# Score stacks ordered place-major: one stack copy writes 16 partitions six apart instead of 16 neighbours

## The chip, the cores and the metric

One core of one Trainium2 chip runs the whole kernel. The metric is the device time of one execution in microseconds (us). Three timed runs of the kernel before gave 610.03 us as median (609.68 to 610.89).

## What is computed

A decoder layer over 8 sequences of 256 tokens with 256 features, all float32: windowed self-attention with 16 heads, causal cross-attention with 16 heads, and a layer of 8 experts with 2 chosen for each token, each followed by a layer norm. Cut to what the change touches:

```
q, k, v = split heads of (x @ Wqkv.T + bqkv)            # 16 heads of 16 places each
scores = einsum('bhid,bhjd->bhij', q, k) / sqrt(16)     # a sum over the 16 places in the head
scores = where(window or causal mask, scores, -inf)
probs = softmax(scores);  y = probs @ v
x = layernorm(x + y @ Wo.T + bo)
# the cross-attention has the same form, with relu on q, k and v
# then top-2 of 8 experts, relu(x @ wi[e]) @ wo[e], and a last layernorm
```

## The kernel before

**Units.** The attention is done in 16 units, one for each layer and sequence (`UNITS`: self-attention "s" and cross-attention "c", interleaved). A table (`PLAN`) gives each segment of a unit a slot, and every engine walks through its own segments in the order of the slots, so that each engine's order is fixed when the program is built. Unit k has 12 score jobs "N" (scores with queries on partitions, from which VectorE, called DVE in the profile, takes the row maxima, L966) and 12 score jobs "T" (the same scores with keys on partitions, which ScalarE, ACT, turns into exponentials, L785). The jobs of one unit are interleaved with those of the next on TensorE (PE).

**Split products.** The scores are float32 in accuracy, yet multiplied in bf16. The projections of q and of k are each split into three bf16 parts (L726, L917, L918, and on GpSimd for the cross-attention's k), in the tiles `parts["q"]` and `parts["k"]`. A score is then the sum of six products of parts, those that `Q_SLOTS = (0, 1, 0, 1, 2, 0)` and `K_SLOTS = (0, 0, 1, 1, 0, 2)` pair up. To do all six in one matmul, the parts are laid below each other along the partitions: a stack has 6 products times 16 places = 96 rows (`KR`), so that one matmul per head contracts 96 rows (L546).

**Stack copies.** A projection has its features on 128 partitions: place in the head times 8, plus half the head's number. The stack needs 16 partitions (the place) with all 16 heads along the row, 8 KB. The engines can't move data across partitions in this way, so `stack_side` issues DMAs from SyncE (SP) at L410: for each unit and side, six copies (one for each product), each of one part, from 128 source partitions of 1 KB to 16 destination partitions of 8 KB, 128 KB in 128 pieces of 1 KB. Product i goes to rows 16 i to 16 i + 15. There are 16 units x 2 sides x 6 = 192 such copies. The six issues of one side stand one behind the other in SP's queue, behind a wait for the split (`split`).

The first score job of a unit waits until both sides have landed (L554, L555):

```
if j == 0:
    ...
    pe.wait_ge(stacked["q"][k % PAIRS], SIDE * (k // PAIRS + 1))
    pe.wait_ge(stacked["k"][k % PAIRS], SIDE * (k // PAIRS + 1))
```

Before the T jobs, three more rows come under the q stack (`MR`): the row maxima, again in three parts. DVE makes them (segment MP, L974 to L977), PE turns them (MT, L575), ACT copies them to `mT` (L768), and a DMA puts the rows at 96 to 98, issued by ACT at L771 for units 0 to 11 and by SP at L428 for the others. Rows 96 to 98 of the k stack are ones (L421). The first T job waits for the rows of maxima (`m_rows`, L582).

**Around it.** There are four pairs of stacks, which share one tile, `arena`. After the attention the same memory takes the experts' weights (1 MB `wi` and 1 MB `wo` each, ACT at L851 and L852); the first of them comes while the last units of the attention are still at work. All other loads (x, context, weights, the residual input at L843) are issued on ACT's and SP's queues between the segments. The expert stage follows (L673, L688, L695 on PE), with the last layer norm behind it.

Of the kernel before, what the change touches and what calls it, by code (L numbers as in the profile page):

```python
# [14 lines left out]
H, HD, WIN = 16, 16, 64  # L15
# [5 lines left out]
Q_SLOTS = (0, 1, 0, 1, 2, 0)  # L21
K_SLOTS = (0, 0, 1, 1, 0, 2)
SIDE = len(Q_SLOTS) * 16
KR = 6 * HD
MR = 3
KEYS0 = {"s": 192, "c": 256}
JOBS = 3 * G
# [25 lines left out]
PAIRS = 4  # L53
# [139 lines left out]
def attention_and_experts(nc: bass.Bass, a, out):  # L193
    with ExitStack() as ctx:
        def sb(name, shape, dt=F32):
            return ctx.enter_context(nc.sbuf_tensor(name, shape, dt))
# [41 lines left out]
        parts = {k: sb(f"parts_{k}", [P, 2, 3, C, T], BF16) for k in "qk"}  # L238
        PAIR_U = H * T
        arena = sb("arena", [P, PAIRS * PAIR_U])  # L240
        stack = {}
# [115 lines left out]
        def emptied(eng, name, k):  # L357

            b, n = WORK_TURN[name, k]
            eng.wait_ge(work_free[b], n + 1)  # L360
# [5 lines left out]
        def last_t(eng, k):  # L366

            eng.wait_ge(byk_full[(JOBS - 1) % 2], (JOBS * k + JOBS - 1) // 2 + 1)

        def rows_of_maxima(k):  # L370

            return mT[0:MR * H, k % 2, :]
# [15 lines left out]
        def _(sp):  # L388
# [16 lines left out]
            def stack_side(side, k):  # L405
                if k >= PAIRS:
                    last_t(sp, k - PAIRS)
                sp.wait_ge(split[side], k + 1)
                for i, part in enumerate(Q_SLOTS if side == "q" else K_SLOTS):
                    sp.dma_start(stack[side, k % PAIRS][i * HD:(i + 1) * HD, :, :], parts[side][:, k % 2, part, :, :])\  # L410
                        .then_inc(stacked[side][k % PAIRS], 16)

            def side_q(k, n, layer, b):
                stack_side("q", k)

            def side_k(k, n, layer, b):
                stack_side("k", k)
                if k < PAIRS:
                    if k == 0:
                        sp.wait_ge(pool_cols, 1)  # L420
                    sp.dma_start(stack["k", k][KR:KR + MR, :, :].rearrange("p h t -> p (h t)").rearrange("p (a b) -> p a b", b=P),  # L421
                                 onesb[0:MR, :].unsqueeze(1).broadcast_to([MR, H * T // P, P])).then_inc(ones_in[k], 16)

            def MT(k, n, layer, b):
                if k < ROWS_BY_ACT:
                    return
                emptied(sp, "MT", k)
                sp.dma_start(stack["q", k % PAIRS][KR:KR + MR, :, :], rows_of_maxima(k)).then_inc(m_rows[k % 2], 16)  # L428

# [48 lines left out]
        def _(pe):  # L478
# [60 lines left out]
            def bank_scores(bank, mask, heads, w, at, emit_pair):  # L539

                mw = mask.shape[2]
                nc.tensor.matmul(bank[:, 0:heads * w].rearrange("p (h t) -> p h t", t=w)[:, :, at:at + mw], identb[:, :],  # L542
                                 mask[:, :, :].broadcast_to([P, heads, mw]), start=True, stop=False, skip_group_check=True)
                for i in range(heads):
                    lhsT, rhs = emit_pair(i)
                    last = nc.tensor.matmul(bank[:, i * w:(i + 1) * w], lhsT, rhs, start=False, stop=(i == heads - 1), skip_group_check=True)  # L546
                return last

            def N(k, j, layer, b):
# [10 lines left out]
                if i == 0:  # L560
                    h0 = 4 * g
                    last = bank_scores(bank, mq0[layer], 4, P, 0, lambda h: (q[0:KR, h0 + h, 0:P], ks[0:KR, h0 + h, 0:P]))
                else:
                    h0, w = 4 * g + 2 * (i - 1), KEYS0[layer]
                    last = bank_scores(bank, mq1[layer], 2, w, w - mq1[layer].shape[2],
                                       lambda h: (q[0:KR, h0 + h, P:T], ks[0:KR, h0 + h, T - w:T]))
                last.then_inc(nat_full[job % 2], 1)
# [11 lines left out]
            def T_(k, j, layer, b):  # L579
# [9 lines left out]
                if i < 2:  # L589
                    h0, w = 4 * g + 2 * i, KEYS0[layer]  # L590
                    last = bank_scores(bank, mk0[layer], 2, w, 0, lambda h: (ks[0:KR + MR, h0 + h, 0:P], q[0:KR + MR, h0 + h, 0:w]))
                else:
                    h0 = 4 * g
                    last = bank_scores(bank, mk1[layer], 4, P, 0, lambda h: (ks[0:KR + MR, h0 + h, P:T], q[0:KR + MR, h0 + h, P:T]))
                last.then_inc(byk_full[job % 2], 1)
# [776 lines left out]
```

## Time and profile before

| what | us |
|---|---|
| median of three timed runs | 610.03 |
| lowest and highest of them | 609.68, 610.89 |
| span of the profiled execution, first to last instruction | 609.4 |
| PE busy in the span | 513.7 |
| DVE busy | 339.5 |
| ACT busy | 212.1 |
| GpSimd (POOL) busy | 146.9 |

The span is all that is shown of the profiled execution's own time; the timed runs lie 0.3 to 1.5 us above it, for what stands ahead of the first and behind the last instruction. The profile's chain of waits, followed back from the last instruction, names PE for the most of it: the expert stage is work of PE from end to end. In the attention, PE is busy between about 60% and 100% of most stretches of 5 us, with idle gaps of 0.5 to 13.6 us whose releasers differ.

### The profile page before, as it was taken

The page shows a single profiled execution, that of the slowest core. Times are in us where ns is not written, and L with a number is a line of the kernel's source. Part 1 is how long each engine was busy: PE and PEld are TensorE (multiplying, and loading weights), DVE is VectorE, ACT ScalarE, POOL GpSimd, SP SyncE. Part 2 cuts the span into 40 slices and gives each one's busy share as a digit, 9 for nine tenths or more (in the row PEclk, how much of TensorE's full clock was granted, in tenths as well). Part 3 has the DMA queues.
Part 4 walks back from the last instruction along what each step waited for, and adds up shares of the span by engine and source line. Part 5 has one row for each costly group of instructions (what it writes and reads, how often), then busy time and mean ns, then how long its engine had stood idle before and what let it go on. Part 6 is the DMA issues. An engine that isn't in the chain of part 4 may idle for free. (4 is left out here: it accounts for less than half of the span.)

```text
span 609.4 us, 12698 instructions
## 1 busy us (share of the span) xinstructions
PE 513.7 (84%) x5028; PEld 398.8 (65%) x5028; DVE 339.5 (56%) x937; ACT 212.1 (35%) x474; POOL 146.9 (24%) x160
## 2 busy tenths in 40 slices
PE   5188597969889999999998978798987999999970
PEld 4056475647666666666676655477777888888860
DVE  3456465555666777777767967775365121333214
ACT  2004244224434544544545535353521110213003
POOL 4000021002002102102122167200213764323440
PEclk9678898889989999999999999799999999999995
DMA  5989927594594694594566584555658734799214
GB/s 164 118 103 150 128 65 123 77 117 53 71 122 98 80 131 97 81 133 95 78 84 135 79 124 141 112 180 170 193 202 263 235 45 55 202 280 299 33 16 146
DMA packets 69383, 77.38 MB, mean 127 GB/s; under 512 B 24095, under 2 KB 62622, under 8 KB 66253
## 3 DMA queue, kind: packets, MB, share of 16 engines
q1 hardware_dynamic: 52456, 37.77, 42.6%
q10 hardware_dynamic: 10724, 33.51, 16.6%
q0 software_dynamic: 6144, 5.29, 5.2%
q8 instruction: 40, 0.66, 0.5%
q14 instruction: 19, 0.15, 0.1%
HBM read 38.74 MB, written 13.74 MB: 86 GB/s over the span
## 5 line engine op out<-in xcount | busy, mean ns | idle before, releaser
L966 DVE TENSOR_REDUCE negm<-nat 128x4 f32<-128x512 f32 (+2 forms) x192 | 120.1, 642 | 86.9 <-PE nat L546 84.6
L785 ACT ACTIVATE probs<-byk 128x512 f32<-128x512 f32 (+1 forms) x192 | 105.6, 563 | 114.8 <-PE byk L546 100.5
L546 PE MATMUL nat<-arena 96*128 96x128 bf16 (+2 forms) x512 | 74.5, 250 | 0.0
L546 PE MATMUL byk<-arena 99*128 99x128 bf16 (+2 forms) x512 | 72.2, 243 | 0.0
L546 PEld LDWEIGHTS nat<-arena 96*128 96x128 bf16 x512 | 47.3, 102 | 16.8 <-issue 3.5
L546 PEld LDWEIGHTS byk<-arena 99*128 99x128 bf16 x512 | 45.8, 99 | 17.8 <-issue 1.3
L542 PE MATMUL nat<-window_q,identb 128*128 128x384 bf16 (+1 forms) x96 | 36.4, 380 | 20.1 <-DMA arena<-parts_k 13.6
L1240 POOL TENSOR_TENSOR resk<-fk,parts_k 128x512 f32<-128x512 f32 x8 | 9.3, 1159 | 158.3 <-ACT fk L726 106.6
L542 PE MATMUL byk<-window_k,identb 128*128 128x384 bf16 (+1 forms) x96 | 34.3, 358 | 11.3 <-DMA arena<-mT 10.6
L673 PE MATMUL work<-woT,arena 128*128 128x160 f32 x256 | 40.2, 312 | 3.1 <-issue 2.5
L673 PEld LDWEIGHTS work<-woT,arena 128*128 128x128 f32 x256 | 36.7, 197 | 5.1 <-issue 4.4
L673 PE MATMUL work<-yn_T,arena 128*128 128x160 f32 x256 | 38.9, 305 | 0.8
L542 PE MATMUL nat<-causal_q,identb 128*128 128x256 bf16 (+1 forms) x96 | 30.6, 319 | 9.3 <-DVE negm L966 5.0
L673 PEld LDWEIGHTS work<-yn_T,arena 128*128 128x128 f32 x256 | 35.2, 190 | 2.6 <-issue 2.0
L1249 POOL TENSOR_TENSOR xres<-xres,rows 128x512 f32<-128x512 f32 x8 | 10.2, 1269 | 107.7 <-DMA xres<-in_x 107.7
L1280 POOL DMA_INDIRECT expert_x<-xres,put x32 | 32.2, 1007 | 12.6 <-issue 7.8
L492 PE MATMUL work<-xT,ws 128*128 128x256 f32 x112 | 29.8, 419 | 5.7 <-DMA xT<-in_x_T 5.7
L542 PE MATMUL byk<-causal_k,identb 128*128 128x256 bf16 (+1 forms) x96 | 30.3, 315 | 3.7 <-ACT probs L785 3.6
L726 ACT ACTIVATE parts_q<-work,bias 128x256 bf16<-128x256 f32 x32 | 13.4, 473 | 52.4 <-PE work L492 52.4
L688 PE MATMUL work<-arena,ws 128*128 128x256 f32 x128 | 29.5, 383 | 0.2
L688 PE MATMUL work<-arena,xT 128*128 128x256 f32 x128 | 29.3, 382 | 0.2
L492 PEld LDWEIGHTS work<-xT,ws 128*128 128x128 f32 x112 | 22.9, 213 | 9.1 <-issue 5.6
(189 smaller groups left out, 884.7 us busy)
## 6 DMA issues: line engine op xcount, KB each, us to landing
arena<-parts_q SPq DMA_DIRECT2D x96, 128.0 KB, 4.8
arena<-parts_k SPq DMA_DIRECT2D x96, 128.0 KB, 5.3
arena<-in_ffn_wi ACTq DMA_DIRECT2D x12, 1024.0 KB, 5.5
arena<-in_ffn_wo ACTq DMA_DIRECT2D x12, 1024.0 KB, 8.8
expert_x<-ranked ACTq DMA_DIRECT2D x4, 650.0 KB, 4.9
xres<-in_x ACTq DMA_DIRECT2D x8, 256.0 KB, 6.1
token_y<-xres SPq DMA_DIRECT2D x8, 256.0 KB, 5.2
xres<-token_y SPq DMA_DIRECT2D x8, 256.0 KB, 3.2
```

The lines of the kernel that those rows point to most:

```text
L492: last = nc.tensor.matmul(bank[:, m * T:(m + 1) * T], w[:, c, m0 + m * P:m0 + (m + 1) * P], tokens[:, c, :], start=(c == 0), stop=(c == C ...
L542: nc.tensor.matmul(bank[:, 0:heads * w].rearrange("p (h t) -> p h t", t=w)[:, :, at:at + mw], identb[:, :], mask[:, :, :].broadcast_to([P, ...
L546: last = nc.tensor.matmul(bank[:, i * w:(i + 1) * w], lhsT, rhs, start=False, stop=(i == heads - 1), skip_group_check=True)
L673: mm = nc.tensor.matmul(bank[:, i * CAP:(i + 1) * CAP], wi[e % WSLOTS][:, c, f * P:(f + 1) * P], xeT[x % 2][:, c, :], start=(c == 0), stop ...
L688: mm = nc.tensor.matmul(bank[:, 0:D], hT[x % 2][:, f, 0:P], wo[e % WSLOTS][:, f, :], start=(f == 0), stop=(f == FC - 1), skip_group_check= ...
L726: last = nc.scalar.activation(dst[:, m, :], bank[:, m * T:(m + 1) * T], func, bias=bias[:, first + m:first + m + 1])
L785: nc.scalar.activation(dst, src, ACT.Exp, scale=0.25).then_inc(exp_ready, 1)
L966: V.tensor_reduce(dst, src, AX, ALU.max, negate=True).then_inc(nat_free[job % 2], 1)
L1240: link(g_.tensor_tensor(resk[:, :, :], fk[:, :, :], p[0], ALU.subtract))
L1249: g_.tensor_tensor(x_b, x_b, bo.unsqueeze(1).broadcast_to([P, QT, D]), ALU.add).then_inc(xb_ready, 1)
L1280: pool.indirect_dma_start(out=x_dram, out_offset=bass.IndirectOffsetOnAxis(ap=put[:, col:col + 1], axis=0), in_=xres[:, tile, :], in_offse ...
```

## The change

The rows of a stack are ordered differently. Before, product i and place p stood in row 16 i + p. Now they stand in row 6 p + i, so that the copy of product i writes rows i, i + 6, ..., i + 90. The q and the k stack are changed alike, so each matmul sums the same 96 products in another order of its rows. Which copies there are, their number, sizes, source and order, the rows 96 to 98, and every other instruction stay: each engine's list of instructions is the same as before, row for row, but for the destination of these 192 copies.

```diff
@@ -21,7 +21,8 @@
 Q_SLOTS = (0, 1, 0, 1, 2, 0)
 K_SLOTS = (0, 0, 1, 1, 0, 2)
 SIDE = len(Q_SLOTS) * 16
-KR = 6 * HD
+PRODUCTS = len(Q_SLOTS)
+KR = PRODUCTS * HD
 MR = 3
 KEYS0 = {"s": 192, "c": 256}
 JOBS = 3 * G
@@ -407,7 +408,7 @@
                     last_t(sp, k - PAIRS)
                 sp.wait_ge(split[side], k + 1)
                 for i, part in enumerate(Q_SLOTS if side == "q" else K_SLOTS):
-                    sp.dma_start(stack[side, k % PAIRS][i * HD:(i + 1) * HD, :, :], parts[side][:, k % 2, part, :, :])\
+                    sp.dma_start(stack[side, k % PAIRS][i:KR:PRODUCTS, :, :], parts[side][:, k % 2, part, :, :])\
                         .then_inc(stacked[side][k % PAIRS], 16)
```

## Rows read from the trace of the kernel before

**Rows 1.** The page: span, and busy time by engine.
```profile
span 609.4 us, 12698 instructions
PE 513.7 (84%) x5028; PEld 398.8 (65%) x5028; DVE 339.5 (56%) x937; ACT 212.1 (35%) x474; POOL 146.9 (24%) x160
```

**Rows 2.** Waits of PE over the span: total us, times, longest us.
```profile
PE nat L542 <- DMA arena<-parts_k: 13.6, 1, 13.6
PE nat L542 <- DVE negm L966: 10.9, 21, 2.0
PE byk L542 <- DMA arena<-mT: 10.6, 3, 6.0
```

**Rows 3.** Stretches: length, busy by engine, PE's granted clock, DMA share, GB/s.
```profile
175.00:180.00 5.00, 5.00 (x53) 3.39 (x51) 3.95 (x13) 2.74 (x6) 0.00 (x0) 1.00 1.17 123
187.00:188.00 1.00, 1.00 (x6) 0.88 (x5) 0.48 (x1) 0.06 (x1) 0.00 (x0) 1.00 1.00 295
378.00:380.00 2.00, 2.00 (x30) 1.41 (x23) 1.02 (x2) 1.11 (x2) 1.52 (x2) 1.00 1.05 420
```

**Rows 4.** Line L410, the six copies issued in 193 to 198 us, nothing before them.
```profile
L410 SPq DMA_DIRECT2D arena<-parts_k x6: 547/600/613, 193.4 to 196.6; - x6
...
DMA to landing us min/median/max: 3.3/4.5/5.4
```

**Rows 5.** Timeline: the first unit's copies on SP, and PE's first score matmul.
```profile
12.49 3.90 SPq L410 DMA_DIRECT2D arena<-parts_q  x6
16.44 3.86 SPq L410 DMA_DIRECT2D arena<-parts_k  x6
...
28.39 0.58 PE L542 MATMUL nat<-window_q,identb 128*128 128x512 bf16 x1 [13.62 <-DMA arena<-parts_k]
```

**Rows 6.** Line L410 in 16 to 21 us: the first unit's k copies.
```profile
L410 SPq DMA_DIRECT2D arena<-parts_k x6: 597/608/615, 16.4 to 19.7; - x6
...
DMA to landing us min/median/max: 5.7/7.1/8.6
```

**Rows 7.** Timeline at 41 us: rows of maxima without copies in the way.
```profile
41.12 1.35 ACTq L771 DMA_DIRECT2D arena<-mT  x1
...
44.14 0.34 PE L542 MATMUL byk<-window_k,identb 128*128 128x384 bf16 x1 [1.48 <-DMA arena<-mT]
```

**Rows 8.** Timeline, 64 to 75 us.
```profile
64.67 4.07 SPq L410 DMA_DIRECT2D arena<-parts_k  x6
...
67.11 0.73 ACTq L771 DMA_DIRECT2D arena<-mT  x1
...
74.43 0.50 PE L542 MATMUL byk<-window_k,identb 128*128 128x384 bf16 x1 [6.01 <-DMA arena<-mT]
```

**Rows 9.** Timeline, 124 to 134 us.
```profile
124.25 3.76 SPq L410 DMA_DIRECT2D arena<-parts_k  x6
...
126.83 0.73 ACTq L771 DMA_DIRECT2D arena<-mT  x1
...
133.56 0.50 PE L542 MATMUL byk<-window_k,identb 128*128 128x384 bf16 x1 [3.09 <-DMA arena<-mT]
```

**Rows 10.** Stretches behind three of the gaps, columns as in rows 3.
```profile
74.40:78.00 3.60, 3.57 (x19) 2.85 (x20) 1.37 (x3) 0.86 (x2) 1.27 (x1) 0.51 1.07 223
133.50:139.40 5.90, 5.84 (x24) 4.89 (x25) 2.75 (x6) 0.98 (x2) 1.27 (x1) 0.51 0.24 57
390.40:395.00 4.60, 4.60 (x33) 2.53 (x34) 2.51 (x7) 1.19 (x2) 0.00 (x0) 0.50 0.01 4
```

**Rows 11.** Timeline: a weight load, the last unit's copies, DVE, and PE's wait.
```profile
376.38 0.47 ACTq L852 DMA_DIRECT2D arena<-in_ffn_wo  x1
...
376.80 3.94 SPq L410 DMA_DIRECT2D arena<-parts_q  x6
...
389.68 0.19 DVE L977 TENSOR_TENSOR mp<-rm,mp 128x32 bf16<-128x32 f32 x1
390.39 0.61 PE L542 MATMUL nat<-causal_q,identb 128*128 128x512 bf16 x1 [4.30 <-DMA arena<-parts_q]
```

## The prediction

> **What bounds the kernel now.** I read the busy times first. PE is busy for 513.7 of 609.4 us [rows 1], so the kernel is PE's in the large, and time can be won only where PE stands idle or works at the low clock. The list of PE's waits says who makes it idle: one wait of 13.6 us for the first unit's k copies and three of 10.6 us together for the rows of maxima [rows 2], and one of 4.3 us for the last unit's q copies [rows 11]. Those are 28.5 us behind DMAs that are stack copies or stand among stack copies. The waits for DVE (10.9 us in 21 pieces, rows 2) aren't touched by this change.
>
> Next comes the rate of the copies. In a stretch where only stack copies move, the DMA engines carry 123 GB/s at a share of 1.17, which is as busy as this column gets [rows 3]. In two other stretches the same engines carry 295 GB/s (rows of 1,040 bytes going to the experts' buffer) and 420 GB/s (weights, among them) at shares of 1.00 and 1.05 [rows 3]. So pieces of about 1 KB aren't slow as such; something about the stack copies is. One side's batch gives the same number: SP issues six copies within 3.2 us (193.4 to 196.6, each 0.60 us); the first lands after 3.3 us and the last after 5.4 [rows 4]. The landings are thus (3.2 + 5.4 - 3.3)/5 = 1.06 us apart, and 131,072 bytes in 1.06 us are 123 GB/s. **A copy needs 1.07 us and is issued every 0.65 us**, so a backlog grows by 0.42 us with each. Of a batch alone the last copy is 2.1 us late; of twelve in a row, as at the start, the last lands 19.7 + 8.6 = 28.3 us, and PE starts at 28.39 [rows 5, 6].
>
> **What the change does to a copy.** Nothing is added or removed: 192 copies, their 128 pieces of 1 KB, their sources and issues are the same. Only where the 16 rows lie changes. No trace here has a copy with rows six apart, so its time is bounded from both sides: 1.07 us as now if the place of the rows doesn't matter, and 131,072 bytes at 420 GB/s [rows 3], 0.31 us, if it was all that held the copies back. That a row costs longer is not excluded either (last rival). I take 0.5 to 0.6 us, nearest to the 295 GB/s of the stretch with pieces of the same size, 0.44 us, with some loss left. What matters is that this is below 0.65 us: then SP's issuing sets the pace and no backlog forms.
>
> A landing then has no backlog in it. The smallest, 3.3 us, holds one copy's own transfer; with 0.5 us less of it I take 2.8 to 3.0 us from issue to landing for every copy of a batch.
>
> **The sum, by the gaps of PE.**
>
> 1. *Start.* The last k copy is issued at 19.7 us and lands at 19.7 + 2.9 = 22.6 in place of 28.3; in front of it nothing else is late, PE has been idle since 28.39 - 13.62 = 14.8 [rows 5]. PE starts its first score job **5.5 us** sooner (ends: 0 and 5.9). From there DVE paces the first twelve jobs as before, and everything follows from them.
> 2. *Second unit's T jobs.* The rows of maxima are issued at 67.11 us, into the backlog of six k copies issued from 64.67 on, and PE starts 7.3 us after it, having waited 6.0 [rows 8]. The same transfer without copies in the way took 3.0 us (41.12 to 44.14, rows 7). Copies are still being issued around it after the change, so I take 3.4 us: **3.9 us** (ends: 0 and 4.3). PE is then idle for 2.1 us, ready at 68.4.
> 3. *Third such gap.* Issued at 126.83, PE starts 6.7 us later after an idle time of 3.09 [rows 9]; with 3.4 us the rows are there 0.2 us before PE comes: **3.1 us**, all of that wait.
> 4. *Clock.* After these two gaps the granted clock is 0.51 for 3.60 and 5.90 us, in which PE is busy for 3.57 and 5.84 [rows 10]: at the full level that work would take about half, 1.8 and 2.9 us less. The third gap goes away, the second shrinks to 2 us; whether the clock then stays up, no row shows. I take half, **2.3 us** (ends: 0 and 4.7).
> 5. *Last unit.* The weights (2 MB, the last issued at 376.38) and six q copies (0.79 MB, from 376.80 on) go out together. At 420 GB/s 2.9 MB need 6.9 us from 377 on, and what a landing needs beside its transfer is 2.9 - 0.5 = 2.4 us, so the copies are there at about 386 rather than 390.4, as PE becomes free (390.39 - 4.30 = 386.09). But DVE has older segments in its queue until 389.68 + 0.19 = 389.87 [rows 11] and reads the first new scores only then, and not about a us after PE's start at 390.39, as now, some 1.6 us later; behind that the low clock (0.50, PE busy 4.60 of 4.60 us, rows 10) goes too. I take **3.0 us** (ends: 1.6, DVE's part alone, and 4.3 + 2.3 = 6.6).
>
> Together 5.5 + 3.9 + 3.1 + 2.3 + 3.0 = 17.8 us. The other copies end before PE asks for them and bring nothing: their cover is that both sides of a unit are issued well ahead of its slot, so I cost them at nothing, and they stay at nothing since they only get sooner. Of the time won a part is lost again where PE arrives earlier at an engine that is not earlier in the same measure (DVE works 3.95 of 5.00 us even in the plain stretch of rows 3). What is late next is DVE's row maxima, PE's second largest wait [rows 2]. I take off 2.8 us, the size of a gap: **15 us** gained. The expert stage from 440 us on has no stack copies and only shifts. The median, 610.0, stands 0.6 us above the span of the profiled execution; I take the gain off the median: **595.0 us**.
>
> **Rivals.** Measuring this kernel can tell about 0.2%, 1.2 us, from no change.
>
> - *Partly relieved.* The 1.07 us has two limits near each other, the writes and something on the side of the reads (each destination row collects pieces from eight source partitions, and this stays), so that a copy takes 0.85 us, above the issue pace. Then twelve copies at the start win 12 x 0.22 = 2.6 us, the two waits for maxima about half of 7.0 = 3.5, the end 1.6, clock nothing: 7.7, **602 us**. For it: nothing shows the read side alone. Against: the rate of 295 GB/s with small pieces was also read from SBUF. Chance 0.13.
> - *The place of the rows doesn't matter.* Each copy is small, and the 1.07 us is what its 128 pieces across partitions cost the DMA engines in any layout. Then all waits stay: **610 us**. Against it: the share of 1.17 with 123 GB/s next to 295 GB/s at 1.00 [rows 3]; for it: no copy in the trace has the same kind of pieces on both sides but another placement. The Trainium skill (DMA: Bandwidth & Descriptors, "Rules for kernel authors") has small transfers pay mostly overhead; by that the spacing would be overhead, while the trace, with landings 1.06 us apart at a smooth 123 GB/s, looks like a rate. Chance 0.05.
> - *Slower: issuing rows six apart costs SP more.* The place is SP's queue at L410. The issue of a copy takes 0.60 us [rows 4]; the longest issue of the 3-row transfer took 1.35 us [rows 7]. From 1.07 us per issue on, issuing is slower than the copies are now. At 1.35 us the twelfth copy at the start is issued at 12.5 + 11 x 1.39 = 27.8 and lands at 30.7, 2.4 us later than now; the later batches have cover enough, and the maxima wait as long as now: **612 us**. Against: the generator gets the same count of rows and pieces. Chance 0.04.
>
> **How the numbers follow.** The forecast, copies faster than their issue, has a chance of 0.78 and its own range of 588 to 600: the sum of the lower ends with no clock won and the full loss is about 5 + 3.5 + 3 + 1.6 - 2.8 = 10.3 (600), that of the upper ends 5.9 + 4.3 + 3.1 + 4.7 + 6.6 = 24.6 with 2.8 off (588). The range reaches up to the partly relieved case: 588 to 603. Faster by over 0.2%: 0.78 + 0.13 = 0.91; the same 0.05; slower 0.04.
>
> **What would show it.** Right: stretches with stack copies alone at about 200 GB/s (131,072 bytes per 0.65 us) and in landings of 2.8 to 3.1 us for first and last alike; PE's first score job at 22.5 to 23; PE's wait for the first k copies near 8 us, for the maxima under 4 in all, for the last q copies gone; L410's issues still 0.60 us each. Wrong: landings still 1.06 us apart (second rival), 0.8 to 0.9 apart (first), issues above 0.8 us (third). If copies are as fast as I say and the time is above 603, the loss I took as 2.8 us is where I failed: PE's waits for DVE or ACT would have grown by as much.

## The result and the profile after

| what | before | after |
|---|---|---|
| median of the runs, us | 609.92 (609.68 to 610.89, 4 runs) | 587.50 (584.78 to 587.93, 4 runs) |
| ratio after to before | | 0.9623, 95% interval 0.9600 to 0.9646 |
| profiled execution: time and span, us | span 609.4 | 587.89, span 586.1 |

The change makes the kernel 22 us faster. The forecast was 595.0 with a range down to 588: the sign and the mechanism of the copies held, and the time fell just below the range. A second measurement, beside later experiments, gave 0.9603 (0.9563 to 0.9644). The time of an execution stands 1.8 us above its span in the kernel after, so the profiled execution of the kernel before, with its span of 609.4 us, was about 1 us slower than the median, and the spans differ by more (23.3 us) than the medians (22.4). Executions over 1.5% above the fastest of their kernel show a lower clock and are left out of all ratios and intervals, though not of the medians.

The page of the kernel after, its first part, which answers to rows 1; here and below lines of code are one further down than before:

```profile
span 586.1 us, 12698 instructions
PE 509.4 (87%) x5028; PEld 395.4 (67%) x5028; DVE 339.0 (58%) x937; ACT 211.9 (36%) x474; POOL 146.4 (25%) x160
```

The same instructions, DVE and ACT as busy as before, and PE 4.3 us less busy with the same 5028 matmuls: that is the clock (0.942 of full speed on average before, 0.958 after). The rest of the 23.3 us is idle time. PE's waits after, in the form of rows 2 (engine, line, waited for: total us, times, longest):

```profile
PE nat L543 <- DVE negm L967: 8.8, 20, 1.5
PE nat L543 <- DMA arena<-parts_k: 6.7, 1, 6.7
PE byk L543 <- DMA arena<-mT: 3.7, 2, 2.0
```

The wait for the first k copies has halved, that for the maxima fell from 10.6 to 3.7, and the waits for DVE, which I had named as what would be late next, did not grow (10.9 before). The copies themselves, line L411 in two stretches: a plain batch, against rows 4, and the first unit's k copies, against rows 6:

```profile
L411 SPq DMA_DIRECT2D arena<-parts_q x6: 546/607/622, 193.2 to 196.4; - x6
...
DMA to landing us min/median/max: 2.3/2.4/2.5
```

```profile
L411 SPq DMA_DIRECT2D arena<-parts_k x6: 597/604/612, 16.5 to 19.7; - x6
...
DMA to landing us min/median/max: 2.3/2.4/2.5
```

Issues still take 0.60 us, and the first and last copy of a batch take the same 2.3 to 2.5 us, even with six q copies ahead: no backlog. Stretches of the kernel after (length, busy by engine, PE's clock, DMA share, GB/s), against rows 3:

```profile
17.00:20.00 3.00, 0.00 (x0) 0.00 (x0) 2.56 (x6) 0.00 (x0) 0.00 (x0) 0.67 0.76 199
358.00:361.00 3.00, 3.00 (x27) 2.69 (x26) 2.93 (x8) 1.31 (x3) 2.37 (x4) 1.00 1.00 352
```

While only stack copies move, 199 GB/s at a share of 0.76: one copy per 0.65 us, the pace of SP's issues, with DMA engines that now have time left (1.17 at 123 GB/s before). In the second stretch the last unit's q copies go out with the experts' weights, at 352 GB/s. The timeline, against rows 5, 8 and 9:

```profile
12.55 3.88 SPq L411 DMA_DIRECT2D arena<-parts_q  x6
16.48 3.84 SPq L411 DMA_DIRECT2D arena<-parts_k  x6
...
22.24 0.59 PE L543 MATMUL nat<-window_q,identb 128*128 128x512 bf16 x1 [6.68 <-DMA arena<-parts_k]
...
58.45 0.74 ACTq L772 DMA_DIRECT2D arena<-mT  x1
...
61.76 0.34 PE L543 MATMUL byk<-window_k,identb 128*128 128x384 bf16 x1 [2.00 <-DMA arena<-mT]
...
109.77 0.73 ACTq L772 DMA_DIRECT2D arena<-mT  x1
...
366.13 0.61 PE L543 MATMUL nat<-causal_q,identb 128*128 128x512 bf16 x1 [1.78 <-DMA arena<-parts_q]
```

The third gap, behind the maxima issued at 109.77 (126.83 before), is gone: no matmul waits for them.

**Where the time went.** Matching the same instruction in both traces cuts the spans into pieces. Each row gives a piece's length before and after:

| piece, from PE's or SP's instruction to the next | before | after | won | of it the wait itself |
|---|---|---|---|---|
| start to PE's first score job | 28.39 | 22.24 | 6.15 | 6.15 |
| to unit 0's first T job | 15.75 | 15.11 | 0.64 | |
| to unit 1's first T job (maxima) | 30.29 | 24.41 | 5.88 | 4.0 |
| to unit 4's q projection | 23.03 | 22.80 | 0.23 | |
| to unit 1's transposed result (L486, now L487) | 10.34 | 7.86 | 2.48 | |
| to the next batch of k copies | 16.45 | 14.77 | 1.68 | |
| to unit 2's output projection (L499, now L500; maxima in it) | 18.43 | 13.79 | 4.64 | 3.1 |
| to the last unit's q copies | 234.12 | 234.09 | 0.03 | |
| to its first score job | 13.59 | 11.06 | 2.53 | 2.5 |
| 44 us on, in the last T jobs | 43.92 | 43.28 | 0.64 | |
| to the end | 175.08 | 176.68 | -1.60 | |

The four waits sum to 15.8 us, of which the prediction had 15.5. (PE's wait at the start fell by 6.9 us, but PE also came to it 0.8 us later; its first score job is 6.15 us sooner.) The pieces that hold no such wait, and the rest of those that do, sum to 9.1 us, and 1.6 us are lost again in the expert stage. For most of the 9.1 us the stretches show where they come from, five from the kernel before and then the same five from the one after:

```profile
28.39:44.14 15.75, 13.16 (x68) 7.91 (x68) 9.68 (x20) 1.09 (x3) 0.00 (x0) 0.73 0.87 97
44.14:74.43 30.29, 22.05 (x192) 15.75 (x193) 16.25 (x33) 9.96 (x21) 1.27 (x1) 0.89 0.99 141
97.46:107.80 10.34, 7.42 (x54) 5.06 (x55) 5.08 (x9) 3.49 (x8) 2.94 (x2) 0.83 0.57 122
107.80:124.25 16.45, 15.69 (x112) 11.72 (x113) 9.69 (x24) 6.23 (x15) 0.00 (x0) 0.90 0.64 81
124.25:142.68 18.43, 12.44 (x100) 9.17 (x99) 7.71 (x17) 5.27 (x13) 1.68 (x2) 0.81 0.66 82
```

```profile
22.24:37.35 15.11, 12.17 (x67) 7.53 (x67) 10.82 (x21) 1.12 (x4) 0.00 (x0) 0.80 0.43 114
37.35:61.76 24.41, 22.03 (x192) 15.56 (x192) 17.29 (x33) 9.57 (x21) 1.27 (x1) 0.93 0.67 175
84.56:92.42 7.86, 6.06 (x54) 4.39 (x54) 4.18 (x9) 3.42 (x8) 2.50 (x2) 1.00 0.35 119
92.42:107.19 14.77, 14.01 (x112) 10.52 (x113) 9.68 (x24) 6.23 (x15) 0.00 (x0) 1.00 0.38 100
107.19:120.98 13.79, 11.20 (x100) 7.59 (x98) 7.58 (x17) 5.17 (x13) 1.67 (x2) 0.88 0.36 99
```

In every pair PE's granted clock is higher after. In the third and fourth it is 0.83 and 0.90 against 1.00 for the same 54 and 112 matmuls, which are 1.36 and 1.68 us less busy. In the third, a wait of PE for DVE also fell from 2.92 to 1.71 us. In the second, a wait of 1.99 us for DVE's row maxima at 49.05 us is gone. Over all pieces behind PE's first score job and ahead of the expert stage, PE is 6.2 us less busy, which is the clock; the other 2.9 of the 9.1 us are waits: these two for DVE make 3.2, and some others grew a little.

One trace of each kernel can mislead here, because the low stretches can lie elsewhere in another execution. The third and fourth stretch again, from the kernel with slow copies for all units but the first two (experiment 4) and from a second execution of the changed kernel (experiment 6):

```profile
88.98:99.30 10.32, 7.40 (x55) 5.05 (x55) 5.07 (x9) 3.56 (x8) 2.95 (x2) 0.83 0.57 123
99.30:115.76 16.46, 15.70 (x112) 11.72 (x113) 9.69 (x24) 6.23 (x15) 0.00 (x0) 0.90 0.64 80
```

```profile
82.99:92.16 9.17, 7.40 (x55) 5.04 (x55) 3.91 (x9) 3.56 (x8) 2.50 (x2) 0.81 0.30 105
92.16:106.92 14.76, 14.00 (x112) 10.51 (x113) 9.68 (x24) 6.22 (x15) 0.00 (x0) 1.00 0.36 95
```

The first pair of rows is as in the kernel before; the second has low clock in one of the two, where the trace above has none. So what each place gave is the reading of one pair of traces. That the clock is higher with fast copies doesn't hang on it: the granted clock over the span was 0.939 to 0.947 in 29 executions of the kernel before and 0.958 to 0.968 in ten of the kernel after, and PE was busy for 503.5 to 509.4 us in two traces of it, against 513.7.

### The profile page after: what moved, and what is told of

Read it like the earlier page. It is cut to its first block and busy times, and to the rows that moved or that the text cites. A ratio compares the mean times of both kernels' runs of the same rounds, so it can differ in the third digit from the quotient of the medians.

```text
span 586.1 us, 12698 instructions
## 1 busy us (share of the span) xinstructions
PE 509.4 (87%) x5028; PEld 395.4 (67%) x5028; DVE 339.0 (58%) x937; ACT 211.9 (36%) x474; POOL 146.4 (25%) x160
## 5 line engine op out<-in xcount | busy, mean ns | idle before, releaser
L543 PE MATMUL nat<-window_q,identb 128*128 128x384 bf16 (+1 forms) x96 | 35.1, 366 | 11.3 <-DMA arena<-parts_k 6.7
L689 PE MATMUL work<-arena,ws 128*128 128x256 f32 x128 | 30.7, 393 | 0.3 <-issue 0.2
L611 PE MATMUL pv<-probs,v_c 128*32 128x128 f32 (+1 forms) x512 | 28.0, 337 | 0.8 <-ACT probs L786 0.7
```

What stands on the lines that cost most here:

```text
L611: last = nc.tensor.matmul(pv[32 * j:32 * j + 32, o + cols[0]:o + cols[1]], vone[layer][:, b % 2, kt, 4 * g + j, :], probs[:, g % 2, j, src ...
L689: mm = nc.tensor.matmul(bank[:, 0:D], hT[x % 2][:, f, 0:P], wo[e % WSLOTS][:, f, :], start=(f == 0), stop=(f == FC - 1), skip_group_check= ...
```

## The experiments

Each run is compared with the kernel before on the same chip; where a time is set against 587.5, the ratios are the safer comparison, since the kernel before itself gave medians of 608.5 to 608.8 beside the experiments, with single runs from 606.1 to 614.9. A difference given in us beside a ratio is that ratio of the time of the kernel before.

**1. The rate alone.** A kernel with nothing but copies of 128 KB, in eight phases with different rows, run once:

```diff
+STEP = {1: lambda i: slice(16 * i, 16 * i + 16),
+        2: lambda i: slice(i // 2 * 32 + i % 2, i // 2 * 32 + 32, 2),
+        3: lambda i: slice(i // 3 * 48 + i % 3, i // 3 * 48 + 48, 3),
+        6: lambda i: slice(i, 96, 6),
+        8: lambda i: slice(i, 128, 8)}
+# (rows read, rows written); None: all 128 partitions, 1 KB of each
+PHASES = [(None, 1), (None, 2), (None, 3), (None, 6), (None, 8), (1, 6), (6, 1), (6, 6)]
```

> Leaves out the whole computation and writes zeros; it only copies, 24 copies of 128 KB in each of 8 phases, 12 issued by SP and 12 by ACT, so that issuing (0.65 us a copy on one queue) allows 0.33 us. Theory: the rows that a copy writes set its time by how many of them crowd together. The kernel before showed 1.06 us for 16 neighbours. Then phase 1 (neighbours) takes 24 x 1.06 = 25 us at 123 GB/s; phases 2 (rows 2 apart), 4 (6 apart) and 5 (8 apart) about half, 13 us at 230 to 250 GB/s; phase 3 (3 apart) between. By the Trainium skill (SBUF - State Buffer, Door 1: The DMA port swizzle) steps 2, 6 and 8 put at most two rows of a copy on one port, step 3 two or three, step 1 four; this is that theory with a number: step 2, though it spans 32 partitions only, is as fast as step 6. Rival A (only the span counts): step 2 gains little. Rival B (pieces across partitions cost the same wherever): all of phases 1 to 5 take 25 us. Phases 6 to 8 read from 16 rows: neighbours to six apart, six apart to neighbours, six apart to six apart. If reading is bound in the same way, phase 6 is as slow as phase 7, 25 us, and phase 8 about 13; if only writes are bound, phase 6 takes 13.

Measured (stretches of that run: length, busy of DVE and POOL, PE's clock, DMA share, GB/s), in the order of the phases, the third in two rows:

```profile
10.00:34.00 24.00, 0.00 (x0) 0.00 (x0) 1.00 1.16 112
40.00:52.00 12.00, 0.00 (x0) 0.00 (x0) 1.00 1.13 215
58.00:62.00 4.00, 0.00 (x0) 0.00 (x0) 1.00 1.14 139
62.00:66.00 4.00, 0.00 (x0) 0.00 (x0) 1.00 1.15 209
78.00:90.00 12.00, 0.00 (x0) 0.00 (x0) 1.00 1.14 210
96.00:106.00 10.00, 0.00 (x0) 0.00 (x0) 1.00 1.14 200
112.00:128.00 16.00, 0.00 (x0) 0.00 (x0) 1.00 0.92 179
134.00:154.00 20.00, 0.00 (x0) 0.00 (x0) 1.00 1.02 118
160.00:170.00 10.00, 0.00 (x0) 0.00 (x0) 1.00 0.95 252
```

Neighbours move 112 GB/s (123 expected), rows 2, 6 and 8 apart 200 to 215 (230 to 250 expected), and rows 3 apart switch between 139 and 209 within their phase. So the place of the written rows decides, and the span isn't what counts: every second of 32 rows is as good as every sixth of 96. Six apart, a copy takes 131,072 bytes at 210 GB/s = 0.62 us, just below the issue pace of 0.65, so the gain inside the kernel has little left to give there.

The Trainium skill (SBUF — State Buffer, "Door 1: The DMA port swizzle") gives the port of every partition and 27.2 GB/s for a port; an estimate from these, with the port that holds the most rows of a copy setting its time, is 109 GB/s for four rows on one port, 145 for three and 218 for two. The measured 112, 139 and 200 to 215 agree within 9%. Counting the ports that a copy reaches, as the same section does for ranges of neighbours, would give an estimate of 354 GB/s or more for rows six apart (13 or 14 ports) and 218 for rows 2 apart (8 ports); the two measured the same, 210 and 215.

The last three phases read from 16 rows, in 16 pieces of 8 KB instead of 128 of 1 KB, so they compare only among themselves. Spread on both sides gives 252 GB/s, reading 16 neighbours and writing six apart 179, the reverse 118. Crowded reads cost too, but less than crowded writes. That part of the expectation, 25 us for phase 6 if reading is bound alike, is out: 24 copies at 179 GB/s take 17.6 us. Nor was 13 us, for writes alone bound, met.

**2. Rows two apart in the kernel.**

```diff
-stack[side, k % PAIRS][i:KR:PRODUCTS, :, :]
+stack[side, k % PAIRS][i // 2 * 32 + i % 2:i // 2 * 32 + 32:2, :, :]
```

> The changed kernel with product i in rows 32*(i//2) + i%2 + 2p: each copy writes every second of 32 neighbouring rows. Theory (at most two rows on a port are enough): copies are again below the issue pace, landings 2.3 to 2.6 us, 587.5 us as the changed kernel. Rival (the wide span is what helps): landings grow within a batch, time between 595 and 610.

Measured 587.24 us, ratio 0.9623 (0.9571 to 0.9676), the same as six apart. Landings of the first unit's k copies are 2.6 to 2.8 us. The wide span is not needed. PE waits 7.0 us for the first k copies, 4.3 for the maxima and 2.3 for the last q copies, each a little more than six apart.

**3. Rows three apart in the kernel**, the dose between.

```diff
-stack[side, k % PAIRS][i:KR:PRODUCTS, :, :]
+stack[side, k % PAIRS][i // 3 * 48 + i % 3:i // 3 * 48 + 48:3, :, :]
```

> The changed kernel with product i in rows 48*(i//3) + i%3 + 3p. In the run that only copies, this placement moved about 140 GB/s (0.94 us a copy) for three of the products and about 215 (0.61) for the other three, 0.78 us on average, above the issue pace of 0.65 us, where six apart is just below at 0.62. Theory (a copy's own time decides the waits, and the whole time follows it): PE's first score job about 1.5 us later than with rows six apart, the waits for maxima between those of the two kernels; 588 to 594 in all. Rival (what helps is anything but neighbours): same as rows six apart.

Measured 592.06 us, ratio 0.9732 (0.9710 to 0.9754), between the two kernels. Its k copies in 16 to 20 us:

```profile
L411 SPq DMA_DIRECT2D arena<-parts_k x6: 597/602/614, 16.6 to 19.8; - x6
...
DMA to landing us min/median/max: 3.4/4.0/4.4
```

Landings of up to 4.4 us against 2.5 and 8.6; PE's waits are 8.2 us for the first k copies (6.7 six apart), 5.9 for the maxima (3.7) and 3.0 for the last q copies (1.8). A copy of 0.78 us on average (from the 139 and 209 GB/s of experiment 1) instead of 0.62 costs the kernel about 1.1%: above the issue pace the time follows the copy's own time.

**4. The start alone, and all but the start.**

```diff
-stack[side, k % PAIRS][i:KR:PRODUCTS, :, :]
+stack[side, k % PAIRS][(slice(i, KR, PRODUCTS) if k < 2 else slice(i * HD, (i + 1) * HD)), :, :]
```

> Rows six apart for units 0 and 1 only, neighbours for the others. Theory (the gain is the sum of separate gaps, nothing is lost later): the start brings 6.2 us and the earlier return of the clock 0.6, so 603.1 us; the waits for maxima and the last q copies stay at 10.6 and 4.3. The unit whose T jobs wait at 74 us is unit 1, and the copies in its way are those of unit 3, neighbours here, so that gap stays. Rival (the later stretches absorb what the start wins): 606 to 610.

Measured 600.04 us, ratio 0.9878 (0.9814 to 0.9941), 7.4 us of 609.9 (3.6 to 11.3), where 6.8 were expected. The waits are as expected: 6.4 us for the first k copies, 10.2 for the maxima, 4.6 for the last q copies. No loss of the start's gain is seen later, as far as so wide an interval can tell.

The complement has `k >= 2` in the same place.

> The complement: neighbours for units 0 and 1, rows six apart for units 2 to 15. Theory: PE's first score job at 28.4 us again, all else as in the changed kernel: 587.5 + 6.8 = 594.3. Rival (pieces aren't additive, because PE coming sooner meets other waits): below 591 or above 598.

Measured 590.90 us, ratio 0.9705 (0.9657 to 0.9753), 18.0 us where 15.6 were expected. The time alone lies 0.1 us beyond the rival's bound of 591; against the kernel before on the same chip, the interval holds the expected 15.6 us (a ratio of 0.9744). PE waits 13.1 us for the first k copies, 2.9 for the maxima, 1.8 for the last q copies. The two parts sum to 25 us against 23 for both; with intervals of 4 and 3 us on either side they are additive as far as this can tell.

**5. The clock, with the waits kept.** On the kernel before, matmuls whose results nobody reads, while PE waits (the waits for a free bank, not shown, now come ahead of them):

```diff
+def keep_busy(bank, n):
+    for _ in range(n):
+        nc.tensor.matmul(bank[:, 0:4 * P].rearrange("p (h t) -> p h t", t=P), identb[:, :],
+                         causal_q[:, :, :].broadcast_to([P, 4, P]), start=True, stop=True, skip_group_check=True)
...
+    keep_busy(byk[job % 2], {1: 24, 3: 12}.get(k, 0))
     pe.wait_ge(m_rows[k % 2], 16 * (k // 2 + 1))
...
+    keep_busy(nat[job % 2], {15: 16}.get(k, 0))
     pe.wait_ge(stacked["q"][k % PAIRS], SIDE * (k // PAIRS + 1))
```

> The kernel before, with rows as neighbours, plus matmuls of a mask into the free PSUM bank during three of PE's waits: 24 ahead of unit 1's first T job (a wait of 6.0 us), 12 ahead of unit 3's (3.1 us), 16 ahead of unit 15's first N job (4.3 us); 0.21 us each at the full clock. The waits stay as long as they are. Theory (most of what the change won beyond its gaps is the clock): the dips behind these gaps go away and the stretches behind them run at the full level: 1.8 us behind unit 1's, up to 2.9 behind unit 3's, up to 2.3 behind unit 15's, so 3 to 7 us less than the kernel before, with PE's waits for DMAs unchanged when the added matmuls are counted in. Rival (PE's clock isn't what paces those stretches, DVE and ACT are): within 1.2 us of the kernel before.

Measured 602.01 us, ratio 0.9842 (0.9790 to 0.9894). By the ratio the kernel is 9.6 us faster (6.4 to 12.8), by the medians 6.8, where 3 to 7 were expected and within 1.2 by the rival. These matmuls compute nothing that is used. The timeline at unit 1's T jobs, and the stretch behind them:

```profile
64.51 0.73 ACTq L778 DMA_DIRECT2D arena<-mT  x1
...
65.75 5.35 PE L551 MATMUL byk<-causal_q,identb 128*128 128x512 bf16 x24
...
71.85 0.34 PE L542 MATMUL byk<-window_k,identb 128*128 128x384 bf16 x1 [0.74 <-DMA arena<-mT]
```

```profile
71.85:94.50 22.65, 20.32 (x188) 15.36 (x189) 13.04 (x32) 10.45 (x22) 4.19 (x4) 1.00 0.48 95
```

The maxima still take 7.3 us from issue to PE, as in rows 8, so the backlog is untouched; but the granted clock is 1.00 over the next 22.65 us, where it was 0.51 for the first 3.60 [rows 10]. The clock that a wait costs is thus real time. That it is more than the 7.0 us of the low stretches directly behind the three waits (1.8, 2.9 and 2.3) is not shown: the interval holds 7.0. Nor does all the gain of this trace lie behind the added matmuls: its span is 7.2 us shorter, and 2.7 of that lie ahead of the first of them, at 65.75 us, where the two kernels do the same work. The wait of 1.99 us for DVE, at 49.05 us in the kernel before, is missing here too, though the start is as late; so it isn't sure that the change removed it.

**6. Four attempts to go further.** First a control, the changed kernel again:

> The changed kernel once more, beside the others of this call. Expected 0.962 of the kernel before, as measured.

Measured 585.38 us, ratio 0.9603 (0.9563 to 0.9644).

Unit 0's k copies issued by ACT:

```diff
 def side_k(k, n, layer, b):
-    stack_side("k", k)
+    if k > 0:
+        stack_side("k", k)
...
+def SK(k, n, layer, b):        # on ACT
+    if k > 0:
+        return
+    act.wait_ge(split["k"], 1)
+    for i, part in enumerate(K_SLOTS):
+        nc.scalar.dma_start(stack["k", 0][i:KR:PRODUCTS, :, :], parts["k"][:, 0, part, :, :]).then_inc(stacked["k"][0], 16)
```

> The changed kernel, with the six k copies of unit 0 issued by ACT instead of SP, so that at the start two queues issue side by side. Theory (at the start SP's issuing, 0.65 us a copy, is the bound now, and copies need 0.62): the k split is ready at about 14.5 us, twelve copies of 0.62 us from 12.5 on are done at about 20.5 plus the landing's fixed part, so PE starts at about 20.5 to 21.5 in place of 22.2: 1 to 1.7 us less than the changed kernel. Rival (the copies themselves are the bound as before): PE starts at 22.2 again, no change; and unit 1 may come later, as ACT issues for 3.9 us ahead of unit 1's q and k: 1 us more.

Measured 590.18 us, ratio 0.9697 (0.9647 to 0.9746): slower than the changed kernel. Its timeline:

```profile
14.71 4.92 ACTq L750 DMA_DIRECT2D arena<-parts_k  x6
20.61 0.88 DVE L922 SCALAR_TENSOR_TENSOR resq<-work,bias,parts_q 128x256 f32<-128x256 f32 x2 [5.93 <-ACT parts_q L728]
...
22.01 0.58 PE L544 MATMUL nat<-window_q,identb 128*128 128x512 bf16 x1 [6.85 <-DMA arena<-parts_k]
```

ACT needs 4.92 us for six issues:

```profile
L750 ACTq DMA_DIRECT2D arena<-parts_k x6: 622/638/1533, 14.7 to 18.9; - x6
...
DMA to landing us min/median/max: 2.9/3.5/3.9
```

One issue takes 1.53 us, the median 0.64; the last starts only 0.8 us sooner than SP's did, and landings take up to 3.9 us where they took 2.5. So PE starts at 22.01, 0.2 us sooner and not the 1 to 1.7 expected. And ACT's next work, unit 1's projections, comes only after the issues; DVE splits those ahead of its first row maxima, which it reads at 29.08 instead of 23.46, so PE waits 6.2 us for DVE at one place where no such wait was over 1.5. For this I had named 1 us; the medians of this run and the control differ by 4.8.

All three ideas together: these copies by ACT, the first expert's weights later, and 16 idle matmuls at the start.

```diff
-        add(first_slot(12 + i) + 30.5 if i < 2 else (197.3, 206.5)[i - 2], "WL", i)
+        add((179.5, first_slot(13) + 30.5, 197.3, 206.5)[i], "WL", i)
...
+    keep_busy(nat[job % 2], {0: 16}.get(k, 0))
```

> The changed kernel, with the k copies of unit 0 by ACT, the first expert's weights (2 MB) issued three slots later so that they go out behind the last unit's q copies, and 16 matmuls of a mask ahead of PE's first score job, which keep it busy while it waits. Theory: the start brings 1 to 1.7 us, the wait for the last q copies (1.8 us) goes, the clock stays up at both places (0.6 at the start, up to 1.7 at the end): 3 to 5 us less than the changed kernel. Rival: DVE's queue paces the end (its older segments end only 1 to 2 us later than the copies now), so the end brings nothing, and the total is 1 us or less.

Measured 594.45 us, ratio 0.9753 (0.9713 to 0.9793), where 3 to 5 us less than the changed kernel were expected; worse still. It holds the fault of the run above. Its median is 4.3 us above that run's. Its trace, of its longest execution, is 7.9 us longer, and 3.0 of these lie between PE's first score job and unit 0's first T job: 23.95 us at a granted clock of 0.59, against 20.93 at 0.71. The idle matmuls had kept the clock at 0.98 up to the first score job (0.89 without them), and it fell behind that. Why it fell so far stays open.

The later weights alone, on the kernel before and on the changed one:

> The kernel before, neighbours, with the first expert's weights (2 MB) issued three slots later, behind the last unit's q copies. Theory (at the end of the attention the copies wait for the weights and for their own rows): six copies alone need 5.4 us from the last issue, landing at about 385.5 on the clock of the kernel before, just as PE is free; the wait of 4.3 us goes and its dip of the clock too: 3 to 6 us less than the kernel before. Rival (DVE's queue holds the place): 1.6 us at most.

Measured 604.71 us, ratio 0.9931 (0.9905 to 0.9958): 4.2 us (2.6 to 5.8), the size of the wait for the last q copies, where 3 to 6 were expected and 1.6 at most by the rival. The trace kept is of the longest execution, 612.40 us, so no time is read from it, but that wait is no longer among PE's waits.

> The changed kernel with the same later weights. Theory: the wait of 1.8 us goes, and a dip behind it: 1 to 3 us less than the changed kernel, about 584 on the chip of the first measurement. Rival (DVE paces that place by now): no change.

Measured 585.66 us, ratio 0.9629 (0.9602 to 0.9657), no difference from the changed kernel's 0.9603 and 0.9623. The wait of 1.8 us is gone from the list here too, and in its place PE waits for DVE in the next 6 us (1.08, 0.32 and 0.55 us), as the rival had it: the piece with the wait is 9.44 us long and the 44 us behind it 44.14, against 11.06 and 43.28.

The last one adds, on top of the later weights, `keep_busy(byk[job % 2], {1: 8}.get(k, 0))` ahead of unit 1's first T job.

> The same, with 8 matmuls of a mask (0.21 us each at full clock) ahead of unit 1's first T job, where PE still waits 2.0 us. Theory: the clock's dip behind that wait, where there is one, goes: up to 1.7 us less than without them. Rival: the runs differ by more than that in their dips elsewhere, no difference to be told.

Measured 585.92 us, ratio 0.9623 (0.9596 to 0.9651), no difference. No version beat the changed kernel by what these runs can tell.

## Why the prediction missed

- **The copy's rate: right.** "No backlog forms" is what landings of 2.3 to 2.5 us show. I took 0.5 to 0.6 us for a copy; it is 0.62 us, and the issue pace rules as forecast. The first and second rival fall with the run on rates, the third with the issues of 0.60 us. The rule of the Trainium skill that I named for the second (DMA: Bandwidth & Descriptors, "Rules for kernel authors") speaks of transfers under 64 KB, and a copy here is 128 KB. In the stretch of 295 GB/s most pieces were not the rows of 1,040 bytes read from SBUF that I held against the first rival: 221 of 287 have 1,024 bytes, as the load of the residual input issued at 184.51 us.
- **The start: right in kind, 0.65 us small.** I took 2.9 us for a landing; it is 2.4.
- **The maxima: right.** 3.9 and 3.1 us forecast, 4.0 and 3.1 measured; the transfer behind copies takes 61.76 - 58.45 = 3.3 us, for which I took 3.4.
- **The last unit: the size near, one step wrong, and some luck.** 3.0 us forecast, 2.5 at the wait and 0.6 in the 44 us behind it; my 3.0 was a choice between ends of 1.6 and 6.6. The wait for the copies was to go, but 1.8 us of it stayed: copies and weights moved at 352 GB/s, not at 420. It cost little, because DVE was late there in any case, as I had said: it reads the first new scores at 391.46 before and 368.05 after, 1.9 us behind PE's start; set against the issue of the q copies (376.80 and 355.07) that is 1.7 us sooner, where I had 1.6.

```profile
391.46 0.69 DVE L966 TENSOR_REDUCE negm<-nat 128x4 f32<-128x512 f32 x1 [1.59 <-PE nat L546]
```

```profile
368.05 1.28 DVE L967 TENSOR_REDUCE negm<-nat 128x4 f32<-128x512 f32 x2
```

- **The clock, step 4: mis-sized, and the first cause of the miss.** I priced only the low stretches directly behind two gaps, at 2.3 us. In the pair of traces PE is 6.2 us less busy outside the waits. Where I had put it there is less: 0.2 us behind the second gap, whose clock is as low as before (0.92 and 0.93), and 1.2 behind the third. The rest lies where I had priced nothing: 1.0 us in the first unit, 3.0 between 97 and 124 us of the kernel before, in two pieces that I had taken for untouched because no stack copy is waited for there, and 0.7 behind the last unit's start, which step 5 had. Two waits for DVE, together 3.2 us, fell too; I had not counted on them, and the run with idle matmuls casts doubt on the larger. That run shows what the clock is worth with the DMA waits kept, 6.4 to 12.8 us; it doesn't show how low stretches far from any copy come to go with fast copies, and that stays open.
- **The loss of 2.8 us, taken off the sum: wrong.** It was the second cause. I argued that PE would meet DVE or ACT sooner, and had no row for the amount. The waits for DVE fell (10.9 to 8.8 us), the stretch of 234 us in the middle is the same within 0.03 us, and the two halves of the change are additive as far as their intervals tell. The 1.6 us in the expert stage are no such loss: PE is busy there for 151.2 us against 150.0 with the same 1781 matmuls, which is the clock again, and the second execution of the changed kernel takes 175.04 us for it, as the kernel before (175.08).

The forecast of 15.0 us and the measured span meet so: 0.3 for the waits, 3.9 for the clock, 2.8 for the loss that didn't come and 2.9 for waits outside, less 1.6 in the expert stage, give 23.3. The range had the upper ends in it (24.6 us) but was cut by the 2.8, which alone put its lower end above the result.

## What to carry to other kernels

When a DMA moves few rows between partitions, look at the GB/s of a stretch where it is alone, against the rate of other pieces of the same size, and try rows that aren't neighbours before changing anything else: here rows two apart were enough, and a contraction doesn't care about the order of its rows. Here it paid up to the point where issuing set the pace. When a wait of PE goes, don't price the clock only directly behind it: compare the mean granted clock and PE's busy time of the whole kernel, from more than one execution, as the low stretches can move from one to the next. And don't take off a general loss for which no row speaks: here 234 us simply shifted. A loss is real where a row shows the other engine late, as DVE is behind the last unit's start.

## What the runs showed of the hardware

- Writes to 16 partitions from 128: 112 GB/s for neighbours, 200 to 215 for rows 2, 6 or 8 apart, 139 and 209 for rows 3 apart, by which rows they are. With 16 pieces of 8 KB, reads of 16 neighbours cost less than writes to them: 179 and 118 GB/s, against 252 with both sides spread.
- Issues of such copies take about 0.60 us on SP alone (one per 0.65 us). With ACT issuing side by side, the medians in the run on rates are 0.63 us for neighbours on both queues, and up to 0.75 on ACT for the spread rows; single issues there reach 0.87, and one of the six by ACT in the kernel took 1.53.
- Idle matmuls during three waits, which neither shorten the waits nor compute anything that is used, make the kernel before 9.6 us faster (6.4 to 12.8). At the start of the changed kernel, ahead of work that DVE paces, 16 of them came with a lower clock behind them and no gain, in a run that held other changes too.
